# Layer 0 attention with two score tiles per transpose and values in two halves of the partitions, and the masks of layer 1 made on VectorE inside the first FFN

## The diff under test

Four parts. (1) The score tile is padded from 56 to 64 columns per head tile, so that a pair of tiles is one 128x128 transpose: 4 transposes and one ScalarE move per batch in place of 8 and 2. The values lie in two halves of the partitions (0 to 55, 64 to 119), with the rest zero, and each weighing matmul takes 128 rows and 128 columns in place of 56 rows and 256 columns. (2) The extraction reads two column blocks of 56 with a per-partition scalar in place of four. (3) `raw_masks` goes from GpSimd to VectorE, behind the quantised activations. (4) GpSimd clears the values first, and makes the picking table only behind the turned FFN weights, together with the clearing of the pads.

```diff
--- before.py
+++ after.py
@@ -135,6 +135,7 @@
     pair = np.zeros((128, 2))
     pair[:TP] = r[:, None] // S == np.arange(2)[None]
     c["pair_mask"] = pair
+    c["half_mask"] = (p[:, None] // HD) % 2 == np.arange(2)[None]
     c["eps"] = np.full((128, 1), EPS)
 
     c["row_head"] = p[:, None] // (ROW_STEP * HD) == np.arange(2)[None]
@@ -468,16 +469,18 @@
     ctx0 = k.sb("ctx0", [128, CTX0], scope=scope)
     kvE = k.sb("kv0_rows", [128, STRIP_CTX, GROUPS0], scope=scope)
     qE = k.sb("q0_rows", [128, STRIP_TOK * GROUPS0 + GROUPS0], scope=scope)
-    val = k.val2[0:S, 0:B_ALL * D].rearrange("s (b h e) -> s b h e", b=B_ALL, h=HEADS)
+    val = k.val2[:, 0:B_ALL * D].rearrange("s (b h e) -> s b h e", b=B_ALL, h=HEADS)
+    halves = (slice(0, S), slice(HALF_ROWS, HALF_ROWS + S))
     ident16 = k.sb("ident_bf16", [128, 128], BF16, scope=scope)
     causal16 = k.sb("causal_bf16", [128, S], BF16, scope=scope)
-    sc = k.sb("scores0", [128, RING, HT, S], scope=scope)
-    W0.take(sc[:].rearrange("p r t s -> p (r t s)"))
-    pT = [ctx0[0:S, 0:HT * 128].rearrange("s (t n) -> s t n", t=HT), k.sb("probs0_T", [S, HT, 128], scope=scope)[:]]
+    padded = k.sb("scores0", [128, RING, HT, HALF_ROWS], scope=scope)
+    W0.take(padded[:].rearrange("p r t s -> p (r t s)"))
+    sc = padded[:, :, :, 0:S]
+    pT = [ctx0[:, 0:HT // 2 * 128].rearrange("s (t n) -> s t n", t=HT // 2), k.sb("probs0_T", [128, HT // 2, 128], scope=scope)[:]]
     top = k.sb("top0", [128, 2, HT], scope=scope)
     inv = k.sb("inverse0", [128, 2, HT], scope=scope)
     sums = k.sb("sums0", [128, 2, HT], scope=scope)
-    ext = k.sb("extract0", [128, 2, 4, S], scope=scope)
+    ext = k.sb("extract0", [128, 2, S], scope=scope)
     (w_in, ctx_in, const_ready, filled, emptied, q_filled, s_done, max_done, shifted, exped, p_turned, p_moved,
      o_done, summed, inv_done, normed, extracted, att_moved, y_done, added) = (
         k.sem("l0a_" + n) for n in (
@@ -485,6 +488,7 @@
             "shifted", "exped", "p_turned", "p_moved", "o_done", "summed", "inv_done", "normed", "extracted",
             "att_moved", "y_done", "added"))
     q_moved = [k.sem(f"l0a_q_moved_{n}") for n in ("act", "dve")]
+    val_zeroed, pads_zeroed = k.sem("l0a_val_zeroed"), k.sem("l0a_pads_zeroed")
     kv_rows = kvE[:].rearrange("p r c -> p (r c)")
     V_FILL, TURN_FILL, K_FILL = 0, FILLS, FILLS + STRIP_B
     ALL_FILLS = K_FILL + FILLS
@@ -543,10 +547,14 @@
             for bl in range(STRIP_B):
                 n = TURN_FILL + bl
                 room(n)
-                for h in range(HEADS):
-                    at = (bl * HEADS + h) * POS + OFF0[h]
-                    ins = pe.matmul(ps[0:S, fill_banks(n), h * STRIPS * HD:(h + 1) * STRIPS * HD],
-                                    kv_rows[:, at:at + S], own_rows, start=True, stop=True)
+                for h4 in range(HEADS // 4):
+                    for h2 in range(2):
+                        for half in range(2):
+                            h = 4 * h4 + 2 * half + h2
+                            at = (bl * HEADS + h) * POS + OFF0[h]
+                            ins = pe.matmul(ps[halves[half], fill_banks(n), 0:HEADS // 2 * STRIPS * HD].rearrange(
+                                "s (h j b e) -> s h b j e", h=HEADS // 4, j=STRIPS, b=2)[:, h4, h2],
+                                            kv_rows[:, at:at + S], own_rows, start=True, stop=True)
                 ins.then_inc(filled, 1)
             W0.turn(pe)
             pe.wait_ge(k.ln["moved"], k.ln_moves + 2)
@@ -580,22 +588,24 @@
             def turn(b):
 
                 pe.wait_ge(normed, b + 1)
-                for a in range(2):
-                    if b >= 1:
-                        pe.wait_ge(p_moved, 2 * (b - 1) + a + 1)
-                    for t in range(4):
-                        ins = pe.transpose(ps[0:S, T_BANK + a, t * 128:(t + 1) * 128], sc[:, b % RING, 4 * a + t, :], k.ident)
-                    ins.then_inc(p_turned, 1)
+                if b == 0:
+                    pe.wait_ge(pads_zeroed, 1)
+                if b >= 2:
+                    pe.wait_ge(p_moved, b - 1)
+                for g in range(GROUPS):
+                    ins = pe.transpose(ps[:, T_BANK + b % 2, g * 128:(g + 1) * 128],
+                                       padded[:, b % RING, 2 * g:2 * g + 2, :].rearrange("p t s -> p (t s)"), k.ident)
+                ins.then_inc(p_turned, 1)
 
             def weigh(b):
 
-                pe.wait_ge(p_moved, 2 * b + 2)
+                pe.wait_ge(p_moved, b + 1)
                 if b >= 2:
                     pe.wait_ge(att_moved, b - 1)
                 for g in range(GROUPS):
-                    ins = pe.matmul(ps[32 * g:32 * (g + 1), O_BANK + b % 2, 0:4 * HALF_ROWS],
+                    ins = pe.matmul(ps[32 * g:32 * (g + 1), O_BANK + b % 2, 0:2 * HALF_ROWS],
                                     val[:, b, 4 * g:4 * (g + 1), :].rearrange("s h e -> s (h e)"),
-                                    pT[b % 2][:, 2 * g:2 * g + 2, :].rearrange("s t n -> s (t n)"), start=True, stop=True)
+                                    pT[b % 2][:, g, :], start=True, stop=True)
                 ins.then_inc(o_done, 1)
 
             def project(i):
@@ -658,10 +668,9 @@
 
                 if b >= 2:
                     act.wait_ge(o_done, b - 1)
-                for a in range(2):
-                    act.wait_ge(p_turned, 2 * b + a + 1)
-                    act.activation(pT[b % 2][:, 4 * a:4 * a + 4, :].rearrange("s t n -> s (t n)"),
-                                   ps[0:S, T_BANK + a, :], ACT.Copy).then_inc(p_moved, 1)
+                act.wait_ge(p_turned, b + 1)
+                act.activation(pT[b % 2].rearrange("s t n -> s (t n)"), ps[:, T_BANK + b % 2, :],
+                               ACT.Copy).then_inc(p_moved, 1)
 
             for i in range(B_ALL + TURN_LAG):
                 if i < B_ALL:
@@ -683,9 +692,14 @@
             for bl in range(STRIP_B):
                 n = TURN_FILL + bl
                 v.wait_ge(filled, n + 1)
-                v.tensor_copy(val.rearrange("s (j l) h e -> s l h j e", l=STRIP_B)[:, bl],
-                              ps[0:S, fill_banks(n), :].rearrange("s (h j e) -> s h j e", h=HEADS, j=STRIPS)
-                              ).then_inc(emptied, 1)
+                if bl == 0:
+                    v.wait_ge(val_zeroed, 1)
+                for half in range(2):
+                    ins = v.tensor_copy(
+                        val.rearrange("s (j l) (h a b) e -> s l a h j (b e)", l=STRIP_B, a=2, b=2)[halves[half], bl, half],
+                        ps[halves[half], fill_banks(n), 0:HEADS // 2 * STRIPS * HD].rearrange(
+                            "s (h j z) -> s h j z", h=HEADS // 4, j=STRIPS))
+                ins.then_inc(emptied, 1)
             W0.move(v)
             v.wait_ge(k.g_done, 1)
             for g in (1, 3):
@@ -699,7 +713,7 @@
                 bank = ps[:, S_BANK + b % 2, 0:HT * S].rearrange("p (t s) -> p t s", s=S)
                 v.wait_ge(s_done, b + 1)
                 if b >= RING:
-                    v.wait_ge(p_turned, 2 * (b - RING + 1))
+                    v.wait_ge(p_turned, b - RING + 1)
                 v.tensor_reduce(top[:, b % 2, :], bank, X, ALU.max).then_inc(max_done, 1)
                 v.wait_ge(max_done, b + 1)
                 v.tensor_tensor(sc[:, b % RING], bank, top[:, b % 2, :].unsqueeze(2).to_broadcast([128, HT, S]),
@@ -717,12 +731,12 @@
             def extract(b):
 
                 v.wait_ge(o_done, b + 1)
-                v.tensor_tensor(ext[:, b % 2], ps[:, O_BANK + b % 2, 0:4 * HALF_ROWS].rearrange(
-                    "p (h q) -> p h q", q=HALF_ROWS)[:, :, 0:S], k.c["group_mask"].unsqueeze(2).to_broadcast([128, 4, S]),
-                    ALU.mult).then_inc(extracted, 1)
+                bank = ps[:, O_BANK + b % 2, :]
+                v.tensor_scalar(ext[:, b % 2], bank[:, HALF_ROWS:HALF_ROWS + S], k.c["half_mask"][:, 1:2], None,
+                                ALU.mult).then_inc(extracted, 1)
                 v.wait_ge(extracted, b + 1)
-                v.tensor_reduce(k.attT[:, b * S:(b + 1) * S], ext[:, b % 2].rearrange("p h q -> p q h"), X,
-                                ALU.add).then_inc(att_moved, 1)
+                v.scalar_tensor_tensor(out=k.attT[:, b * S:(b + 1) * S], in0=bank[:, 0:S], scalar=k.c["half_mask"][:, 0:1],
+                                       in1=ext[:, b % 2], op0=ALU.mult, op1=ALU.add).then_inc(att_moved, 1)
 
             def add(i):
 
@@ -744,8 +758,12 @@
 
         @block.gpsimd
         def _(pool):
+            pool.memset(k.val2[:, 0:B_ALL * D], 0.0).then_inc(val_zeroed, 1)
             pool.memset(k.kx[:].rearrange("p u t k -> p (u t k)").bitcast(F32), 0.0).then_inc(k.kx_zeroed, 1)
             pool.memset(k.pick[:].rearrange("p i t r z -> p (i t r z)").bitcast(F32), 0.0).then_inc(k.pick_done, 1)
+
+            pool.wait_ge(W0.turned, 4)
+            pool.memset(padded[:, :, :, S:], 0.0).then_inc(pads_zeroed, 1)
```

(17 more changed lines are left out.)

## The computation

```python
def _L0_xattn_ref(q, k, v, Wq, Wk, Wv, Wp):
    ...
    Q = (q @ Wq).reshape(b, N_HEAD, sq, hd_k)
    K = (k @ Wk).reshape(b, N_HEAD, sk, hd_k)
    V = (v @ Wv).reshape(b, N_HEAD, sk, hd_v)
    wei = jnp.einsum('bhqd,bhkd->bhqk', Q, K)
    causal = jnp.arange(sq)[:, None] >= jnp.arange(sk)[None, :]
    wei = jnp.where(causal[None, None], wei, -jnp.inf)
    att = jnp.einsum('bhqk,bhkd->bhqd', jax.nn.softmax(wei, axis=-1), V)
    out = jnp.swapaxes(att, 1, 2).reshape(b, sq, D_V)
    return out @ Wp

def _L0_ffn_ref(x, clip_x, clip_down, w_gate, w_up, w_down):
    ...
    def _act_fake_quant(x, clip_factor):
        scale = jax.nn.sigmoid(clip_factor) * jnp.max(jnp.abs(x)) / QMAX
        return jnp.clip(_ste_round(x / scale), -QMAX - 1.0, QMAX) * scale
    ...
    xq = _act_fake_quant(x, clip_x[0])
    gate = jnp.einsum('bsh,ih->bsi', xq, _weight_fake_quant(w_gate))
    up = jnp.einsum('bsh,ih->bsi', xq, _weight_fake_quant(w_up))
    h = _act_fake_quant(jax.nn.silu(gate) * up, clip_down[0])
    return jnp.einsum('bsi,hi->bsh', h, _weight_fake_quant(w_down))

def _L1_xattn_ref(query, keys, values, W_q, W_k, W_v, W_o, query_pos, key_pos, mask):
    ...
    scores = jnp.where(mask[:, None, :, :] == 0, -jnp.inf, scores)
    m = jnp.max(scores, axis=-1, keepdims=True)
    e = jnp.exp(scores - m)
    attn = e / (1.0 + jnp.sum(e, axis=-1, keepdims=True))
    ...
x = x + jnp.tanh(g_xattn[0]) * _L0_xattn_ref(_layernorm(x, axis=-1), ctx_1024, ctx_1024, ...)
x = x + jnp.tanh(g_ffn[0]) * _L0_ffn_ref(_layernorm(x, axis=-1), ...)
x = x + jnp.tanh(g_xattn[1]) * _L1_xattn_ref(_layernorm(x, axis=-1), ctx_1024, ctx_1024, ...)
...
x = x + jnp.tanh(g_ffn[3]) * _L3_ffn_ref(_layernorm(x, axis=-1), ...)
```

## Where the time went without the edit

| what | value |
|---|---|
| time before, median of 2 runs | 602.77 us (602.59 to 602.95) |
| profiled execution: its time, and the span of its slowest core (core 7) | 604.32 us, 602.5 us |
| spans of all 8 cores | 586.8 to 602.5 us |
| busy, PE / VectorE / ScalarE / GpSimd | 419.0 / 398.9 / 288.3 / 219.5 us |
| start of the first scores of layer 0; last add of layer 0 attention | 62.27 us; 147.34 us |
| eight transposes of one batch, at granted clock 1.00 and at 0.50 | 1.06 us; 1.91 us |
| weighing of one batch (L596), at 1.00 and at 0.50 | 0.64 us; 1.08 us |
| turning of the values (L548), 128 instructions | 11.51 us, from 23.95 us |
| clearing of the key rows (L747), 12000 columns | 10.10 us |

### One profiled run, no edit

How to read it: one execution, slowest core, us unless ns; L and a number is a source line. 1 busy time by engine, 2 the same in 40 slices (tenths; PEclk the granted TensorE clock), 3 DMA queues, 4 the chain that set the end, 5 groups by cost and what they waited for, 6 DMA issues and landing times. The chain is left out here.

```text
span 602.5 us, 10308 instructions; the slowest of 8 cores (586.8 to 602.5 us)
## 1 busy us (share of the span) xinstructions
PE 419.0 (70%) x3849; PEld 278.6 (46%) x3849; DVE 398.9 (66%) x955; ACT 288.3 (48%) x486; POOL 219.5 (36%) x211
## 2 busy tenths in 40 slices
PE   4798898995243586885745589992545778877733
PEld 1564574673112274673742458772343435343311
DVE  2611593676773879693468976755636768889965
ACT  1626352443231486773342457853525556655621
POOL 9000161531510141230005931003813759787720
PEclk9868795586555789898785759996659989999976
DMA  8500019075000117025995000004070536060000
GB/s 230 139 1 2 1 38 193 1 151 153 0 0 1 54 51 155 1 54 101 264 240 139 0 1 23 1 2 161 2 192 2 131 74 153 4 154 2 2 0 5
DMA packets 13501, 43.33 MB, mean 72 GB/s; under 512 B 1806, under 2 KB 2046, under 8 KB 13452
## 3 DMA queue, kind: packets, MB, share of 16 engines
q1 hardware_dynamic: 13452, 42.68, 28.0%
HBM read 23.61 MB, written 0.06 MB: 39 GB/s over the span
## 5 line engine op out<-in xcount | busy, mean ns | idle before, releaser
L2645 DVE TENSOR_REDUCE ps<-ps 125x16 f32<-125x896 f32 x48 | 52.5, 1093 | 16.7 <-PE ps L2543 16.6
L2623 ACT ACTIVATE probs<-ps 125x896 f32<-125x896 f32 x48 | 44.0, 917 | 31.9 <-PE ps L2576 31.9
L2708 POOL TENSOR_TENSOR folded<-probs 125x448 f32<-125x448 f32 x48 | 54.4, 1136 | 2.6 <-ACT probs L2623 1.6
L755 POOL TENSOR_TENSOR scores<-scores,inverse 128x448 f32<-128x448 f32 x16 | 16.3, 1019 | 84.5 <-DVE inverse L715 84.5
L2576 PE MATMUL ps<-own_head,minus_top_T 128*128 128x448 bf16 x96 | 27.3, 366 | 17.4 <-ACT minus_top_T L2615 17.3
L1711 DVE CUSTOM_DVE_ANT_0 l1a_logits<-ps,l1a_mask 112x1000 f32<-112x1000 f32 (+1 forms) x32 | 28.7, 935 | 7.7 <-PE ps L1535 7.6
L1637 ACT ACTIVATE parts_region<-parts_region,xn_T 112x1500 f32<-112x1500 f32 x16 | 24.8, 1550 | 18.9 <-DVE xn_T L1717 18.7
L1535 PE MATMUL ps<-k_rows,l2a_q_blocks 128*112 128x500 bf16 x48 | 22.2, 462 | 14.9 <-DVE xn_T L1711 12.4
L1637 ACT ACTIVATE l1a_logits<-l1a_logits,xn_T 112x1500 f32<-112x1500 f32 x16 | 24.8, 1550 | 15.3 <-DVE xn_T L1717 15.2
L2543 PEld LDWEIGHTS ps<-q_blocks,k_rows 128*128 128x128 bf16 x384 | 24.1, 100 | 12.9 <-issue 2.8
L2543 PE MATMUL ps<-q_blocks,k_rows 128*128 128x112 bf16 x384 | 27.5, 216 | 3.6 <-DMA k_rows<-k_parts 1.8
(11 more groups left out here) (398 smaller groups left out, 1120.9 us busy)
## 6 DMA issues: line engine op xcount, KB each, us to landing
k_rows<-parts_region SPq DMA_DIRECT2D x24, 375.0 KB, 7.1
k_rows<-k_parts SPq DMA_DIRECT2D x24, 375.0 KB, 5.3
l2a_fside<-in_fside SPq DMA_DIRECT2D x8, 656.2 KB, 20.5
parts_region<-in_ctxT SPq DMA_DIRECT2D x4, 750.0 KB, 6.1
experts<-in_experts SPq DMA_DIRECT2D x6, 384.0 KB, 5.3
ctx<-in_ctxT SPq DMA_DIRECT2D x2, 750.0 KB, 8.5
l1a_mask<-in_mask SPq DMA_DIRECT2D x2, 656.2 KB, 14.9
l2a_mask<-in_mask SPq DMA_DIRECT2D x2, 656.2 KB, 6.8
```

The source lines that it names most:

```text
L2623: act.activation(pr[:, m % RING, :].rearrange("p (a n) -> p a n", a=2), slot_banks(m)[0:CH], ACT.Exp).then_inc(exped, 1)
L2645: v.tensor_reduce(top(m).rearrange("p (a h) -> p a h", a=2), slot_banks(m)[0:CH].rearrange("p a (h q) -> p a h q", q=S), X, ALU.max).then_ ...
L2708: pool.tensor_tensor(folded[:, m % FOLD_RING, :].rearrange("p (h q) -> p h q", h=HEADS), z[:, :, 0:S // 2], z[:, :, S // 2:S], ALU.add).th ...
```

## On the chip

Run time went down by 3.3%.

| | before | changed |
|---|---|---|
| time, median (lowest to highest) | 604.45 us (600.16 to 618.09, 10 runs) | 583.15 us (579.84 to 589.11, 11 runs) |
| ratio | | 0.9672, 95% interval 0.9629 to 0.9715 |
| spans of the 8 cores in the profiled execution | 586.8 to 602.5, mean 593.9 us | 569.7 to 581.1, mean 575.4 us |

What follows compares the result with a forecast made beforehand. VectorE, held up beside GpSimd, was taken to bound the layer 0 FFN, and a nearly gapless TensorE the attention loop. From 602.8 us, 7 and 11 came off and 0.4 was added: about 585 us, range 577 to 592.

Steps and rivals of the forecast that it cites:

- two scalings by VectorE stand still beside GpSimd's mask work: Layer 0 FFN: scalings of 8 and 896 columns fall from 2.15 and 5.75 us to about 0.15 and 0.65.
- The masks on VectorE: Layer 0 FFN: two passes of 1500 columns, about 1.05 us each, fit VectorE's 2.85 us wait for ScalarE's first hidden chunk.
- The turn of the values: Value turn: the count of matmuls stays; more, smaller copies cost about 0.4 us.
- The attention loop: Attention loop: about 13 us saved over 16 batches, less 2 for waits on layer 1's context load and GpSimd's normalisation; gain 11.
- The work per batch: Attention loop, TensorE: half as many transposes save about 0.5 us a batch at the higher clock, 0.95 at the lower.
- The weighing: Attention loop, TensorE: halved weighing saves another 0.3 us a batch at the higher clock and 0.5 at the lower.
- The extraction: Attention loop, VectorE: sheds about 0.55 us a batch, as the 0.54 us reduction becomes an operation on 56 columns.
- The mechanism, that TensorE's work sets the loop: Attention loop: TensorE is busy nearly without a gap, at the lower clock above all, so less TensorE work shortens it.
- The clock: Attention loop: about eleven batches save 0.5 to 0.6 us each and five save 1.4 us, making 13 us.
- The sum: Whole kernel: 602.8 - 7 - 11 + 0.4, about 585 us.
- late hand-offs in the loop: Attention loop: hand-offs set the period; 0.4 us more per batch eats the FFN's 7, about 602 us; within 2% 0.14.

## Afterwards

### Why the prediction was right in its sum and wrong in two of its terms

**The main cause.** The largest single part of the gain is 7.0 us in the layer 0 FFN, and it is shown by the move in both directions. With the masks on VectorE, the stretch from the last add of the attention to VectorE's first hidden product takes 17.2 us, in the changed kernel and in the kernel before with the masks alone moved; with the masks on GpSimd it takes 24.2 us, in the kernel before and in the changed kernel with the masks put back; each of these on all eight cores. With them put back the whole kernel took 592.99 us in place of 583.15. The prediction said that two scalings by VectorE stand still beside GpSimd's mask work and that 7.1 us of it come off; this step was right. How it works can be read off the instructions: GpSimd's two masks took 5.28 us from 156.62 us and 5.26 us from 161.97 us, and VectorE's two scalings ended at 161.92 and at 167.70 us, 0.02 and 0.48 us behind one of them, while a reduction (1.22 us, with the masks elsewhere too) and operations on one column (0.15 us) beside them were not slowed. The second scaling is recorded as starting 0.02 us ahead of the second mask and waited for it all the same. So here even a scaling of 8 columns waits until the GpSimd instruction beside it has ended. The Trainium skill (SBUF — State Buffer, "SBUF: two separate sides") says the same: VectorE's two-port modes and GpSimd share a pair of ports under an exclusive lock that is held for the whole instruction; this trace agrees, with 2.15 us for 8 columns that take 0.23 us alone. The masks on VectorE were forecast at 1.05 us each and took 0.93 us.

**The turn of the values was mis-sized: forecast 0.4 us more, measured 4.5 us less.** The prediction counted the matmuls, found the same number, and let them cost the same. It did not ask on which halves of the output partitions they fall. In the kernel before all wrote partitions 0 to 55, and one started every 52 ns (93 ns at the lower clock). In the changed kernel heads alternate between partitions 0 to 55 and 64 to 119, and the second of each pair starts 7 ns behind the first. The turn went from 6.7 to 3.8 us at the higher clock and from 12.1 to 6.1 us at the lower. With the same matmuls in the order lower half first, upper half after, it took 5.5 and 9.7 us, and the kernel 589.70 us: the order of the two halves is what makes it short. The Trainium skill (TensorEngine Tiling (Array Packing), "Key Properties") says that different tiles of the array can load weights and multiply in parallel; the 7 ns agree.

**The attention loop was mis-sized: forecast 11 us less, measured 1.4 us less** (81.2 to 79.8 us, means of eight cores). Three things are in this.

- The work per batch was over-rated. Four packed transposes take 0.66 us at the higher clock and 1.11 at the lower, in place of 1.06 and 1.91 for eight: 0.4 and 0.8 us saved, not 0.5 and 0.95. The starts of single transposes lie 109 and 213 ns apart in either kernel, so each one taken away saves about that much, and the time behind the last start stays. The weighing went from 0.64 to 0.42 and from 1.08 to 0.66 us: 0.2 and 0.4, not 0.3 and 0.5. The extraction lost 0.38 us (0.91 to 0.53), not 0.55.
- The mechanism, that TensorE's work sets the loop, was right at a like clock. At a mean granted clock of 0.79 to 0.80 the unpacked loop took 80.5 us, the packed one 73.4 us, and the packed one with each transpose issued twice 80.2 us. That is 7 us in place of 11.
- The clock was forecast as it had been, and was not. The changed kernel's loops had 47.5 us at granted clock 0.50 on average, those before 32.4 us. Within each kernel, a core's loop stretch behind the copies grows by 0.4 to 0.5 us for every microsecond more at 0.50 (before, from 36.0 us with 11.0 at 0.50 to 41.9 us with 24.9). Estimated from that, 15 us more at 0.50 cost 6 us, which with the measured 1.4 us makes up the 7 us.

Why the clock fell more is open. The three profiles of packed loops with the key rows copied in full had mean clocks of 0.70, 0.69 and 0.71, the three with unpacked or doubled transposes 0.80, 0.78 and 0.79. With the copies cut to 128 of 1500 columns the packed loop had 0.70 and the unpacked one 0.65, but there the granted clock was 0.81 in place of 1.00 on half and on all of the cores. Beside the clock, TensorE idled 11.0 us in the changed loop in place of 7.3 us, mainly behind normalised scores. The longest of these waits, 3.1 to 3.9 us on seven of the eight cores, comes where ScalarE and VectorE stand behind the copies of key rows and the load of key positions; with the copies cut no such wait was over 1.5 us. The idle time fell to 6.9 us in the changed kernel, and at like mean clocks the loop took 70.8 in place of 73.4 us and 76.7 in place of 80.2 us; but in the kernel before it fell as well, to 3.5 us. The copies thus cost both kernels, and the 3.4 to 3.7 us by which the changed one idles more have a cause that no run singles out.

**What the prediction did not have.** Layer 3's attention, untouched, took 140.5 us in place of 144.6 us, mean of eight cores. Its time at granted clock 0.50 went from 24.0 to 14.3 us. Over the 48 core profiles of the six kernels with full copies its length is about 135.4 us plus 0.38 us for each microsecond at 0.50, which gives 3.7 of the 4.1 us. The four of them that are neither of the two had 140.9 to 143.2 us. So this part follows the clock, and one profile of each kernel does not say whether the change has a hand in it.

**The sum.** 7 and 11 us were forecast and 0.4 us taken off: 17.6 us. 7.0, 4.5, 1.4, 4.1 and 1.5 us of mean span came, 18.5 us. The likeliest time of 585 us was met within 2 us because a gain in the value turn that was not seen and a milder clock in layer 3 stood in for the loop's missing 10 us. That the sum was met so closely is luck. The route by which it would not have been faster, late hand-offs in the loop, appeared in part (3.7 us more idle time of TensorE) but was smaller than the work saved.

### What to carry to other kernels

Look for small VectorE operations with long durations beside a long GpSimd instruction: here moving 10.6 us of mask work to VectorE, where it costs 1.9 us inside a wait, took 7 us off the path. When a layout splits small matmuls over two halves of the output partitions, alternate the halves: the count stays and the time may halve. Price work taken from a full TensorE at a like granted clock, and expect that a different loop may get a different clock.

### What the runs showed of the hardware that was not expected

- Two matmuls of 56 output rows on different halves of the partitions start 7 ns apart, also the float32 ones here with 128 contraction rows; on the same half they start 52 ns apart (93 ns at granted clock 0.50).
- A packed 128x128 float32 transpose costs as much as a 128x56 one: their starts lie 109 ns apart at the higher clock and 213 ns at the lower in both kernels. Halving the number saves 38 to 42% of a batch's time from first start to last end, since the first start of a group (165 in place of 131 ns to the next) and the 273 ns of the last transpose do not halve.
- One mask of 112x1500 from int32 to float32 takes GpSimd 5.26 us and VectorE 0.93 us.
- A loop with less work on TensorE ran at a lower mean granted clock (0.70 against 0.80), and the same loop with transposes doubled ran at 0.79. These are one profile of eight cores each; two more profiles of the loop with less work had 0.69 and 0.71.
